# Value products of two of six chunk pairs per unit, as three products of float16 halves

**Profile.** How to read it: one execution, slowest core, us unless ns; L and a number is a source line. 1 busy time by engine, 2 the same in 40 slices (tenths; PEclk the granted TensorE clock), 3 DMA queues, 4 the chain that set the end, 5 groups by cost and what they waited for, 6 DMA issues and landing times.

```text
span 532.5 us, 10193 instructions; the slowest of 8 cores (529.3 to 532.5 us)
## 1 busy us (share of the span) xinstructions
PE 492.4 (92%) x3902; PEld 360.1 (68%) x3902; DVE 331.7 (62%) x623; ACT 228.2 (43%) x630; POOL 269.7 (51%) x268
## 2 busy tenths in 40 slices
PE   3999899898999999889999999999999999999895
PEld 2966568686777677755666668766668756665694
DVE  1386857468456667876667766587755687573232
ACT  1623443124545556414565533455444355455111
POOL 9055501125293320014889975359853398678201
PEclk9999999999999999999999999999999999999899
DMA  7960000002212222800000000000000000000000
GB/s 200 287 164 1 2 1 1 0 2 70 70 37 70 70 71 71 269 5 1 0 7 11 1 1 1 6 18 2 2 0 1 11 14 1 1 1 1 2 1 17
DMA packets 13755, 19.85 MB, mean 37 GB/s; under 512 B 2523, under 2 KB 9976, under 8 KB 13578
## 3 DMA queue, kind: packets, MB, share of 16 engines
q1 hardware_dynamic: 13706, 19.18, 12.7%
HBM read 18.20 MB, written 0.41 MB: 35 GB/s over the span
## 4 chain that ended last, share of the span: by engine, by line
PE 75%; DVE 11%; ACT 8%; issue 3%; DMA 1%; POOL 1%; SPq 0%; ACTq 0%; POOLq 0%; DVEq 0%
PE psum L612 71%; PE psum L701 2%; ACT prob_ring L984 2%; ACT probsT L984 2%; DMA a_bo<-in_L_attn_bo 1%; DVE pmax L1409 1%; DVE xf_tok L1203 1%; PE psum L650 1%; PE psum L815 1%; DVE stat L1195 1%; ACT hid L984 1%; DVE kblock L1364 1%; DVE drec L1419 1%; ACT q_hl L984 0%; PE psum L791 0%
## 5 line engine op out<-in xcount | busy, mean ns | idle before, releaser
L984 ACT ACTIVATE prob_ring<-psum 120x400 f32<-120x400 f32 (+2 forms) x224 | 101.2, 467 | 149.5 <-PE psum L612 147.1
L1558 POOL TENSOR_TENSOR scores<-scores,prob_ring 120x800 f32<-120x800 f32 x63 | 119.3, 1894 | 25.4 <-ACT prob_ring L984 19.9
L1409 DVE TENSOR_REDUCE pmax<-psum 100x2 f32<-100x960 f32 (+1 forms) x96 | 107.7, 1156 | 33.5 <-PE psum L612 33.4
L612 PE MATMUL psum<-prob_ring,ctx_tok 120*64 120x200 f32 (+1 forms) x768 | 75.6, 339 | 0.0
L612 PE MATMUL psum<-q_hl,hid 128*120 128x400 f16 (+1 forms) x192 | 67.8, 353 | 3.8 <-ACT prob_ring L984 1.3
L612 PEld LDWEIGHTS psum<-prob_ring,ctx_tok 120*64 120x64 f32 (+1 forms) x768 | 50.9, 136 | 21.8 <-issue 9.7
L612 PE MATMUL psum<-hid,q_hl 128*100 128x480 f16 (+1 forms) x192 | 54.9, 367 | 3.7 <-DVE q_hl L1401 2.3
L612 PEld LDWEIGHTS psum<-q_hl,hid 128*120 128x120 f16 (+1 forms) x192 | 25.2, 132 | 37.7 <-ACT prob_ring L984 19.1
L612 PE MATMUL psum<-q_hm,kblock 65*121 65x400 f16 (+1 forms) x144 | 48.0, 334 | 0.0
L1558 POOL TENSOR_TENSOR scores<-prob_ring 121x800 f32<-121x800 f32 x16 | 30.1, 1883 | 32.8 <-ACT prob_ring L984 32.5
L1481 POOL TENSOR_TENSOR kblock<-expq,rows_sb 128x400 f16<-128x400 f16 x32 | 26.5, 852 | 35.8 <-PE psum L612 26.2
(11 more groups left out here) (188 smaller groups left out, 900.1 us busy)
## 6 DMA issues: line engine op xcount, KB each, us to landing
prob_ring<-in_head_w SPq DMA_DIRECT2D x16, 288.0 KB, 2.8
f_W<-in_L_ffn_W SPq DMA_DIRECT2D x2, 1024.0 KB, 11.6
prob_ring<-in_head_w SPq DMA_DIRECT2D x16, 96.0 KB, 2.8
ctx_tok<-in_ctx SPq DMA_DIRECT2D x4, 360.0 KB
a_weights<-in_a_weights SPq DMA_DIRECT2D x1, 1024.0 KB
prob_ring<-in_head_w SPq DMA_DIRECT2D x16, 64.0 KB, 3.0
f_W<-in_L_ffn_w_gate SPq DMA_DIRECT2D x1, 1024.0 KB, 6.9
a_weights<-in_L_ffn_w_up SPq DMA_DIRECT2D x1, 1024.0 KB, 9.2
```

The lines of the kernel that those rows point to most:

```text
L612: return nc.tensor.matmul(out, lhsT, rhs, start=start, stop=stop)
L984: return nc.scalar.activation(out, in_, func, **kw)
L1409: V.tensor_reduce(pmax[:, 2 * heads:2 * heads + 2, piece:piece + 1], w[0:T, :, 0:chunk_at((piece + 1) * CPIECE) - chunk_at(piece * CPIECE) ...
L1558: G.tensor_tensor(psums[0:K, :, :], old[0:K, :, :], prob[g % 4][0:K, :, :], ALU.add)\
```

**Starting point.**

| what | value |
|---|---|
| time, median of 3 runs | 534.37 us (534.32 to 534.5) |
| the profiled execution | time 534.32 us, span 532.5 us on the slowest core (529.3 to 532.5) |
| granted TensorE clock of the cores | 0.996 to 0.998 |
| busy: TensorE matmul / weight load | 492.4 us (92%) / 360.1 us (68%) |
| busy: VectorE / GpSimd / ScalarE | 331.7 (62%) / 269.7 (51%) / 228.2 us (43%) |
| chain of waits, by engine | PE 75%, DVE 11%, ACT 8% |

**Reference program.**

```python
kv_rope = kv_c * cos[None] + _rotate_half(kv_c) * sin[None]
k_r = jnp.einsum('bld,hdr->bhlr', kv_rope, W_kr)
scores = jnp.einsum('bhsr,bhlr->bhsl', q_r, k_r)
attn = jax.nn.softmax(scores, axis=-1)
ctx_c = jnp.einsum('bhsl,bld->bhsd', attn, kv_rope)   # the value products
ctx_lat = jnp.einsum('bhsd,hkd->bshk', ctx_c, w_kc_kv)
out = ctx_lat.reshape(b, s, H * K) @ Wo.T
```

**Change tried.** For pairs 2 and 4 of each unit the value product is no longer one float32 product but three float16 ones: high keys with high probabilities, low keys with high probabilities, and high keys with low probabilities. The keys' halves are made once a slot (item "split_keys": ScalarE the high, VectorE the low half). The probabilities' halves are made for each such pair: ScalarE copies the pair to float16 right behind the exponential of its second chunk, and VectorE subtracts that copy from the float32 (item "low_prob", behind the other items of the pair's own step). There is one buffer of these halves, so the copy of a pair waits until the products of the split pair before it are through. TensorE waits for the low half ahead of all three products. All exponentials get a factor of 16, which the softmax sum cancels. The halves live in the room of a tile that the front part used. Pairs 0, 1, 3 and 5 keep their float32 products.

```diff
-        vaug = per_slot("vaug", [T, H0, VROWS])
+        vaug_room = sb("vaug", [P, SLOTS, H0 * VROWS])
+        vaug = [vaug_room[0:T, j].rearrange("t (h d) -> t h d", h=H0) for j in range(SLOTS)]
...
+        SPLIT_PAIRS = (2, 4)
+        parts16 = vaug_room[:].rearrange("p j d -> p (j d)").bitcast(F16)
+        NSPLIT = 2 * len(SPLIT_PAIRS)
+        key_parts = parts16[0:KP, 0:SLOTS * 2 * NSPLIT * LAT].rearrange("p (j l c d) -> p j l c d", j=SLOTS, l=2, c=NSPLIT)
+        prob_parts = parts16[:, SLOTS * 2 * NSPLIT * LAT:SLOTS * 2 * NSPLIT * LAT + 4 * UQ].rearrange("p (l s q) -> p l s q", l=2, s=2)
+        log_scale = sb("log_scale", [P, 1])
...
+        def split_keys(j):
+
+            return [ctx_room[:, j, 2 * p:2 * p + 2, :] for p in SPLIT_PAIRS]
+
+        def split_number(g):
+
+            U, p = divmod(g, PAIRS)
+            return U * len(SPLIT_PAIRS) + SPLIT_PAIRS.index(p)
...
+            if g == 0 or u == UNITS - 1 and p == 0 and j + 1 < SLOTS:
+                late.append(("split_keys", j + (g > 0), 0))
...
                 items += [("sums", U - 1, 0)] if p == 3 and U >= 1 else []
                 items += rest
+                items += [("low_prob", g, 0)] if p in SPLIT_PAIRS else []
                 items += [("query", U + 2, 0)] if p == PAIRS - 2 and U + 2 < NU else []
...
                     pe.wait_ge(sem("context_copied"), U)
+                if p in SPLIT_PAIRS:
+                    pe.wait_ge(sem("prob_low"), split_number(g) + 1)
+                    if split_number(g) % len(SPLIT_PAIRS) == 0:
+                        pe.wait_ge(sem("key_split"), U // UNITS + 1)
+                    for s in range(2):
+                        c = 2 * p + s
+                        K = chunk_keys(c)
+                        at = SPLIT_PAIRS.index(p) * 2 + s
+                        for low_k, low_p in ((0, 0), (1, 0), (0, 1)):
+                            for half in range(2):
+                                last = mm(psum[half * LAT:(half + 1) * LAT, ACC, 0:HU], key_parts[0:K, U // UNITS, low_k, at, :],
+                                          prob_parts[0:K, low_p, s, half * HU:(half + 1) * HU], c == 0 and (low_k, low_p) == (0, 0),
+                                          c == NCH - 1 and (low_k, low_p) == (0, 1))
+                    last.then_inc(sem("pairs_used"), 1)
+                    return
...
-                run(prob[g % 4][0:K, s, :], psum[0:K, SCORE[n % len(SCORE)], 0:UQ], ACT.Exp).then_inc(sem("chunk_exp"), 1)
+                run(prob[g % 4][0:K, s, :], psum[0:K, SCORE[n % len(SCORE)], 0:UQ], ACT.Exp, bias=log_scale[0:K, :])\
+                    .then_inc(sem("chunk_exp"), 1)
+                if s == 1 and g % PAIRS in SPLIT_PAIRS:
+                    before_it = split_number(g) - 1
+                    if before_it >= 0:
+                        U, at = divmod(before_it, len(SPLIT_PAIRS))
+                        act.wait_ge(sem("pairs_used"), U * PAIRS + SPLIT_PAIRS[at] + 1)
+                    act.wait_ge(sem("chunk_exp"), n + 1)
+                    run(prob_parts[0:K, 0], prob[g % 4][0:K]).then_inc(sem("prob_high"), 1)
...
+                    elif what == "split_keys":
+                        need(act, "keys_rotated", i)
+                        for n, keys in enumerate(split_keys(i)):
+                            last = run(key_parts[:, i, 0, 2 * n:2 * n + 2, :], keys)
+                        last.then_inc(sem("key_high"), 1)
...
+                        need(dve, "key_high", i)
+                        for n, keys in enumerate(split_keys(i)):
+                            last = V.tensor_tensor(key_parts[:, i, 1, 2 * n:2 * n + 2, :], keys,
+                                                   key_parts[:, i, 0, 2 * n:2 * n + 2, :], ALU.subtract)
+                        last.then_inc(sem("key_split"), 1)
+                    elif what == "low_prob":
+                        need(dve, "prob_high", split_number(i))
+                        K = chunk_keys(2 * (i % PAIRS))
+                        V.tensor_tensor(prob_parts[0:K, 1], prob[i % 4][0:K], prob_parts[0:K, 0], ALU.subtract)\
+                            .then_inc(sem("prob_low"), 1)
...
+            G.memset(log_scale[:], float(np.log(PSCALE)))
```

More of the change, by code:

```diff
@@ L57 @@
 NPIECE = 3
+PSCALE = 16.0
 UH = 4
```

**Effect.** The edit cost 10.6% of the run time.

The changed kernel takes 591.62 us against 534.43 us for the kernel before, run beside it: a ratio of 1.106, with a 95% interval of 1.1044 to 1.1075. It is 57 us slower. Single runs (648.46 us among the four of the changed kernel) fell into a slower state with a lower granted clock on one die; the ratios and intervals leave such runs out, the medians do not.

The account below looks back on a forecast made before the run. TensorE, nearly always at work, was taken to bound the kernel: ten units' waits at 1.7 us, four small waits and 2 us of key splitting, about 21 us, less some 5 of gain, gave 16 more: 551 us, range 537 to 564.

Parts of the forecast that it names:

- pair 4's waits: Ahead of pair 4's products: TensorE waits for VectorE's subtraction in ten units at 1.7 us each.
- the clock: TensorE behind a wait: the prediction had no term for a lower granted clock and counted only the waits themselves.
- pair 2's waits: Ahead of pair 2's products: four small waits; in the case worked out the subtraction ends at 365.85, TensorE arrives at 365.56.
- the keys' split: Making the high and low halves of the keys: 2 us added in all.
- where TensorE would wait: At pair 4: the subtraction, queued behind maxima, reciprocal and its product, ends at 370.9 to 371.3; TensorE arrives at 369.37.
- the gain of the float16 products: Value products of pairs 2 and 4: 0.15 to 0.2 us saved a pair, 5 to 6 us over 32 pairs.
- the subtraction's length: VectorE's subtraction over 800 elements: about 1.0 us, twice a unit, from 0.574 us over 400.
- the stretching by GpSimd: VectorE's subtractions may be lengthened beside GpSimd's additions, as a product was from 0.37 to 0.77 us: up to 10 us more.
- ScalarE's copies: Float16 copies of the probabilities on ScalarE: they fit into its idle time, with no cost counted.

**Why the prediction was wrong.**

The forecast was slower, by 16 us to 551 us; it came out 57 us slower, at 591.62 us. The direction and the place of the main wait held. The sum had no term for the lower clock behind a wait, took the waits ahead of pair 4 too short, and took those ahead of pair 2 as next to nothing.

**The main cause.** VectorE's subtraction for the low half of pair 4's probabilities stands behind two maxima, the reciprocal of the sums and its product in VectorE's fixed order, and runs beside GpSimd's additions. In one unit of the changed kernel TensorE was ready for pair 4 at 396.54 us, the subtraction began at 396.73 and took 2.66 us, and the products began at 399.53. The subtraction made TensorE wait 2.0 to 4.6 us in nine of sixteen units. Without that one subtraction, all else kept, the kernel took 547.43 us: it is worth 44.2 of the 57 us. With the reciprocal and its product moved behind it in three of four units the kernel took 551.5 us: 40.1 us were a matter of order. Of the 44.2 us, 17.7 were the lower clock, so the 57 us are 26.5 for the lateness of pair 4's subtraction itself, 17.7 for the clock and 12.8 for all the rest. The forecast's 16 us were 17 for pair 4's waits, nothing for the clock, and some 4 for pair 2's waits and the keys' split, less 5 of gain.

**Right: where TensorE would wait.** The prediction counted what VectorE has to do between pair 2 and pair 4 and found the subtraction late by 1.5 to 1.9 us in about ten units. The waits came at that place, in twelve units, 31.5 us in all. With only pair 2 split the kernel took 548.06 us, with only pair 4 split 574.14 us.

**Right: the gain of the float16 products.** They were to save 0.15 to 0.2 us a pair. In the changed kernel, where the clock is at its upper level, twelve of them start 0.51 us ahead of what follows (371.61 to 372.12) and the float32 pair behind them 0.68 us ahead (372.12 to 372.80): 0.17 us a pair, 5.4 us over 32. The prediction took the float16 products at half a float32 record's time each, for which it showed no row; twelve took 0.51 us where it had 0.55 to 0.65, and a float32 pair 0.68 where it had 0.78. The difference was right, and too small to matter. From the timeline of the changed kernel (start, us, engine; in brackets the idle time and what ended it):

```profile
369.76 1.15 ACT L1020 ACTIVATE prob_ring<-psum,log_scale 120x400 f32<-120x400 f32 x2
...
370.54 0.97 DVE L1448 TENSOR_TENSOR vaug<-prob_ring,vaug 120x800 f16<-120x800 f32 x1
...
371.61 0.71 PE L633 MATMUL psum<-vaug 120*64 120x200 f16 x12 [0.93 <-ACT prob_ring L1020]
...
372.12 0.87 PE L633 MATMUL psum<-prob_ring,ctx_tok 120*64 120x200 f32 x8
...
372.80 0.54 PE L633 MATMUL psum<-ptotal,ones 121*64 121x200 f32 x4
```

**The step that failed first: the clock.** The sum counted a wait as its own length. Behind most of the waits of 2 us and more the granted clock stood at 1.2 GHz, in one unit from about 398.0 to 404.9 us, and the stretch there from pair 4 to the next pair 0 took 7.84 us where it had taken 5.53. With the nine long waits filled by products that nobody reads, and VectorE's work as late as before, the kernel took 573.95 us. So 17.7 us of the loss was the clock, on top of the waiting.

**The term that was mis-sized: the subtraction's length.** It was taken as 1.0 us, with the stretching by GpSimd as an afterthought worth up to 10 us. Alone it took 0.97 to 0.98 us; where an addition was under way when it came up it took up to 2.67 us. With the product of the reciprocal stretched as well (1.83 us, where the prediction took 0.77 at most, though another unit of the kernel before shows 1.86) and the lower keys in the queue, the longest wait was 4.64 us. The lateness itself is what the subtraction costs less what the clock costs, 44.2 - 17.7 = 26.5 us (the trace has 31.5 us of waits there), where the prediction had 17.

The Trainium skill states in "SBUF — State Buffer", section "SBUF: two separate sides", that VectorE and GpSimd share one pair of ports as an exclusive lock: an operation of VectorE with two inputs from SBUF takes it against a GpSimd operation that reads SBUF, whichever starts first keeps it for the whole instruction, and the other blocks. The traces agree that one of the two waits for the other: where the subtraction came up behind an addition it took 2.66 us instead of 0.98, and where both came up together (in the changed kernel at 410.95 and 410.88 us) it took 0.98 us and the addition 2.80 instead of 1.88. In that second place the addition's record begins 0.07 us ahead of the subtraction's, so these records don't show that the first to start always wins.

**The term that was nearly left out: pair 2's waits.** The prediction counted four small waits for pair 2's subtraction and let ScalarE's copies fit into its idle time. Without pair 4's subtraction the kernel still was 12.8 us slower than before. The bias on the exponentials alone is worth 2 us (536.63 against 534.7 us). That leaves 10.8 us net, or some 16 us of added cost when the products' gain of 5.4 us is put beside it. In the trace of that run TensorE sat idle 8.8 us ahead of pair 2's products, in all sixteen units, where the kernel before shows no idle time. The view puts 7.2 of them down to ScalarE's exponentials, within this line, and the rest to nothing:

```profile
PE psum L633 <- ACT prob_ring L1023: 10.8, 32, 0.9
```

But in every one of those sixteen units the products begin 0.10 us after the end of pair 2's subtraction, while the nearest end of an exponential lies 0.0 to 1.4 us away; in the changed kernel's lines above, the exponentials end at 370.91, the subtraction at 371.51, and the products begin at 371.61. So these are waits for VectorE as well. ScalarE's copies for pair 4 show in TensorE's waits for a row of the next unit's queries that ScalarE writes behind them: 3.8 us, against 1.1 in the kernel before and with pair 2 alone split. No run took pair 2's subtraction away, so what it costs is read from the trace and not measured; some 4 to 5 of the 16 us stay open.

**What fell.** The first wording was that TensorE's wait for the low half is the cause. With that wait taken away, and the subtraction left in place, the kernel still took 573.75 us: the wait moved to the lower halves of the queries, which VectorE makes next. Taking away one wait on the late engine only uncovered the next one here; what counted was that engine's queue.

**What to carry to other kernels.**

An engine that is busy 62% of the time can still have no slack at the one place where another engine needs its result: write down its queue between the two points, in order, with the durations beside the neighbours that slow it, before adding an item there. If the new item feeds the engine that bounds the kernel, put it ahead of work that nobody waits for yet; here that order alone was worth 40 us. Count a long wait of TensorE twice: as its length, and as the time at the lower clock that follows. And check the name that a view gives for the end of a wait against the ends of the instructions just before it.

**What the runs showed of the hardware.**

- In the changed kernel each core had nine waits of 2.0 to 4.6 us ahead of pair 4, and six to nine of them, by core, came with a fall to 1.2 GHz; its waits of 0.2 to 1.6 us ahead of pairs 2 and 4 did not on any core. No clear limit shows: a wait of 2.99 us on one core came without it, and with the sums moved behind the subtraction one of 1.69 us came with it on two of eight cores. Keeping TensorE at work on anything through the waits kept 2.4 GHz (mean granted clock 0.995 to 0.999 over the eight cores against 0.953 to 0.974).
- A subtraction of two SBUF operands by VectorE and an addition by GpSimd don't share the time: one of them waits (0.98 or 2.66 us for the one, 1.88 or 2.80 us for the other).
- A bias read from a column of constants lengthens an exponential of 400 columns from 502 to 593 ns. The Trainium skill, "ScalarE: Activation LUTs", section "What ACT_TABLE_LOAD costs", gives about 93 ns for each such operand; the 91 ns here agree.
- Twelve float16 products of 200 columns into the two halves of PSUM's partitions took 0.51 us from start to what followed, four float32 ones 0.68 us: three float16 products for one float32 product are no more than a quarter faster here.
